# Latent attention: probabilities weighed with the values in three bursts per pair of heads

## The diff under test

`weigh` is called three times per pair in place of eight. Each call handles four consecutive chunks of the second pass: key tiles 0 and 1, key tiles 2 and 3, key tiles 4 to 7. It is called two steps behind the last chunk of its burst. `pT` has six buffers per head, taken in the order of the chunks, in place of four (two per half of the queries). The number of matmuls, exponents and transfers is as before.

```diff
-    LAST_OF = [max(n for n in range(N) if T_CHUNKS[n][0] == kt) for kt in range(TILES)]
+    BURST, KEPT = 4, 6
+    BURSTS = N // BURST
...
-        pT = [[[sb(f"pT{e}{c}{j}", [P, CHUNK]) for j in range(2)] for c in range(2)] for e in range(2)]
+        pT = [[sb(f"pT{e}{j}", [P, CHUNK]) for j in range(KEPT)] for e in range(2)]
...
-                if 0 <= k < STEPS and k % N in LAST_OF:
-                    key_tile_done(k // N, LAST_OF.index(k % N))
+                if 0 <= k < STEPS and k % BURST == BURST - 1:
+                    burst_done(k // N, k % N // BURST)
...
-            def weigh(it, kt):
-                k = it * TILES + kt
-                pe.wait_ge(exp_done, 2 * (it * N + LAST_OF[kt] + 1))
-                pe.wait_ge(selected, 2 * (k + 1))
-                if kt == 0 and it:
+            def weigh(it, burst):
+                chunks = range(burst * BURST, (burst + 1) * BURST)
+                pe.wait_ge(exp_done, 2 * (it * N + chunks[-1] + 1))
+                pe.wait_ge(selected, 2 * (it * TILES + T_CHUNKS[chunks[-1]][0] + 1))
+                if burst == 0 and it:
                     pe.wait_ge(oT_copied, it)
-                for c in range(kt // PER, 2):
+                for n in chunks:
+                    kt, c = T_CHUNKS[n]
                     at = max(kt * P - c * CHUNK, 0)
                     for e in range(2):
...
-                if k >= 2:
-                    act.wait_ge(weighed, k - 1)
+                if i >= KEPT:
+                    act.wait_ge(weighed, (i - KEPT) // BURST + 1)
```

More of the change, by code:

```diff
@@ L412, in mla_attend @@
     assert len(T_CHUNKS) == N and TILES == 2 * PER
-    LAST_OF = [max(n for n in range(N) if T_CHUNKS[n][0] == kt) for kt in range(TILES)]
+    BURST, KEPT = 4, 6
+    BURSTS = N // BURST
+    assert N % BURST == 0 and N % KEPT == 0
     LAG = N + 6
@@ L463, in own_blocks_up_to, with steps @@
             return (i // N) * TILES + sum(own_block(n) for n in range(i % N + 1))
-        def steps(seen_step, asking_step, key_tile_done, maxima_done, pair_done):
+        def steps(seen_step, asking_step, burst_done, maxima_done, pair_done):
             for i in range(STEPS + LAG + N):
@@ L560, in weigh @@
                         last = nc.tensor.matmul(o_bank[strip:strip + VD, at:CHUNK],
-                                                v_all[:, it, kt, e * VD:(e + 1) * VD], pT[e][c][k % 2][:, at:CHUNK],
+                                                v_all[:, it, kt, e * VD:(e + 1) * VD],
+                                                pT[e][(it * N + n) % KEPT][:, at:CHUNK],
                                                 start=kt == 0, stop=kt == PER * (c + 1) - 1)
@@ L626, in exponent @@
                 i = it * N + n
-                kt, c = T_CHUNKS[n]
-                k = it * TILES + kt
+                _, c = T_CHUNKS[n]
                 first, width = asking(n)
-                if k >= 2:
-                    act.wait_ge(weighed, k - 1)
+                if i >= KEPT:
+                    act.wait_ge(weighed, (i - KEPT) // BURST + 1)
                 for e in range(2):
                     act.wait_ge(t_full[e], i + 1)
-                    nc.scalar.activation(pT[e][c][k % 2][:, first - c * CHUNK:CHUNK],
+                    nc.scalar.activation(pT[e][i % KEPT][:, first - c * CHUNK:CHUNK],
                                          t_bank[(2 * i + e) % T_LANES][:, 0:width], ACT.Exp, scale=SCALE)\
@@ L642, in copy_maxima, with copy_oT @@
                 nc.scalar.copy(max_rows[it % 2][:, :], ring_bank("maxima", it)[0:2 * TILES, 0:P]).then_inc(max_copied, 1)
-            def copy_oT(it, kt):
-                if kt < TILES - 1:
+            def copy_oT(it, burst):
+                if burst < BURSTS - 1:
                     return
-                act.wait_ge(weighed, (it + 1) * TILES)
+                act.wait_ge(weighed, (it + 1) * BURSTS)
                 if it:
@@ L662, in select @@
                 for e in range(2):
-                    own = pT[e][c][(it * TILES + kt) % 2][:, at:at + P]
+                    own = pT[e][(it * N + n) % KEPT][:, at:at + P]
                     pool.wait_ge(exp_done, 2 * (it * N + n) + e + 1)
```

## The computation

```python
q = jnp.concatenate([q_content, q_rope], axis=-1)      # 16 + 32 dimensions
k = jnp.concatenate([k_content, k_rope], axis=-1)
scores = jnp.einsum('bhqd,bhkd->bhqk', q, k) * scale
scores = jnp.where(causal[None, None], scores, -jnp.inf)
attn = jax.nn.softmax(scores, axis=-1)
out = jnp.einsum('bhqk,bhkd->bhqd', attn, v)
```

## The kernel as it stood

| what | value |
|---|---|
| median of 3 runs | 4844.56 us (4841.6 to 4848.49) |
| the profiled execution | 4848.85 us, span 4847.1 us |
| TensorE matmuls (PE) busy, whole span | 4427.5 us, 91% |
| VectorE (DVE) / ScalarE (ACT) / GpSimd (POOL) busy | 65% / 55% / 39% |
| 300 to 400 us, inside the attention: PE / DVE / ACT / POOL busy | 97.47 / 59.97 / 42.56 / 16.57 us |

### Its profile

One profiled execution on the slowest core, in us unless ns is written; L12 is line 12 of the kernel. 1 busy time (PEld: TensorE's weight loads), 2 busy tenths in 40 slices (PEclk: granted clock), 3 DMA queues, 4 the chain that ended last, 5 costly groups with the idle time before them and its releaser, 6 DMA issues. The chain is left out here.

```text
span 4847.1 us, 95079 instructions
## 1 busy us (share of the span) xinstructions
PE 4427.5 (91%) x29952; PEld 2913.7 (60%) x29952; DVE 3154.7 (65%) x5591; ACT 2648.4 (55%) x7286; POOL 1908.3 (39%) x1604
## 2 busy tenths in 40 slices
PE   4689994999999999999999999999999688885999
PEld 2443333666666666666666666666666466663666
DVE  4465544777777777777777777777777466664222
ACT  1224442777767776777677767776777333332222
POOL 1001113555545555555455555554555133331000
PEclk9799997999999999999999999999999899996999
DMA  0000003111121112111211121112111200000000
GB/s 18 0 2 1 1 1 139 34 34 34 32 86 34 34 34 92 34 32 31 86 34 34 34 92 34 34 32 60 34 34 32 103 16 13 13 9 21 5 5 6
DMA packets 142249, 169.91 MB, mean 35 GB/s; under 512 B 34215, under 2 KB 123930, under 8 KB 140252
## 3 DMA queue, kind: packets, MB, share of 16 engines
q1 hardware_dynamic: 141404, 168.44, 12.2%
q0 software_dynamic: 768, 0.53, 0.0%
HBM read 99.01 MB, written 20.99 MB: 25 GB/s over the span
## 5 line engine op out<-in xcount | busy, mean ns | idle before, releaser
L1147 PE MATMUL lt_a<-lt_wqkv,lt_xsT 128*128 (+1 forms) x2304 | 1106.6, 603 | 2.6 <-ACT lt_xsT L1360 2.6
L1650 POOL TENSOR_TENSOR lt_turn_s<-lt_raw,lt_rot_s 128x512 f32<-128x512 f32 x384 | 662.1, 1745 | 1050.4 <-DVE lt_ss L1490 1050.4
L1398 ACT ACTIVATE lt_sm<-lt_sm,lt_minus_max 128x128 f32<-128x128 f32 x1536 | 594.1, 396 | 1.1
L1147 PEld LDWEIGHTS lt_a<-lt_wqkv,lt_xsT 128*128 128x128 f32 x2304 | 401.5, 191 | 312.5 <-issue 297.3
L1655 POOL TENSOR_TENSOR lt_rn<-lt_ss,lt_minus_half 128x16 f32<-128x16 f32 x192 | 560.4, 2919 | 0.0
L1147 PE MATMUL lt_o<-lt_w,lt_yT 128*128 128x341 f32 x1536 | 481.5, 457 | 16.0 <-ACT lt_yT L1419 16.0
L1368 ACT ACTIVATE lt_raw<-lt_a 128x512 f32<-128x512 f32 x384 | 228.3, 595 | 445.8 <-PE lt_a L1147 443.0
L1488 DVE TENSOR_REDUCE lt_ss<-lt_turn_s 128x16 f32<-128x1024 f32 x192 | 233.2, 1215 | 310.1 <-issue 168.3
L1147 PEld LDWEIGHTS lt_o<-lt_w,lt_yT 128*128 128x128 f32 x1536 | 287.8, 193 | 179.0 <-issue 48.5
L1147 PE MATMUL lt_o<-lt_wo,lt_oT 128*128 128x256 f32 x1536 | 347.2, 379 | 0.0
L1498 DVE TENSOR_TENSOR lt_turn_c<-lt_raw,lt_rot_c 128x1024 f32<-128x1024 f32 x192 | 335.2, 1746 | 0.0
(11 more groups left out here) (265 smaller groups left out, 8695.1 us busy)
## 6 DMA issues: line engine op xcount, KB each, us to landing
lt_v_back<-lt_v SPq DMA_DIRECT2D x192, 256.0 KB, 2.9
lt_wqkv<-in_ffn_wqkv SPq DMA_DIRECT2D x6, 3072.0 KB, 14.8
lt_xs<-tower_rows SPq DMA_DIRECT2D x192, 64.0 KB, 1.8
lt_x<-tower_rows SPq DMA_DIRECT2D x96, 128.0 KB, 2.0
tower_rows<-lt_out_tile SPq DMA_DIRECT2D x96, 128.0 KB, 1.7
lt_w<-in_ffn_w SPq DMA_DIRECT2D x6, 1364.0 KB
lt_trig<-in_trig SPq DMA_DIRECT2D x48, 128.0 KB, 2.1
lt_wo<-in_ffn_wo SPq DMA_DIRECT2D x6, 1024.0 KB, 5.6
```

The costliest lines, as they stand in the source:

```text
L1147: return nc.tensor.matmul(out, lhsT, rhs, start=start, stop=stop)
L1398: last = nc.scalar.activation(tile, tile, ACT.Exp, bias=minus_max[b][:, r, e, i:i + 1], accum_out=total[:, r, e, i:i + 1])
L1650: last = nc.gpsimd.tensor_tensor(turn_s[:, half, :, first:first + H2], raw[b][:, half, :, other:other + H2], rot_s[:, half, first:first + ...
```

## On the chip

The kernel now needs 0.58% more time.

The changed kernel takes 4874.75 us (median of 4 runs, 4869.07 to 4878.55) beside 4846.52 us for the kernel before in the same comparison: the ratio is 1.0058, 95% interval 1.0041 to 1.0076, so it is slower by 28.2 us. The profiled execution has a span of 4870.6 us, 23.5 us above the one of before.

The account below looks back on a forecast made before the run. It took SyncE's 16 transfers (11.78 us) plus the TensorE work behind them to bound each pair, the period staying about 26.2 us at full clock; 37 us of clock loss made 4882 us, range 4841 to 4900.

Parts of the forecast that it names:

- The stretch under the transfers: Turned maxima to next pair's first asking product: SyncE's 16 row transfers hold it at 11.78 us, which no TensorE reordering shortens.
- The estimate of TensorE's own work in the new order: Ahead of the first asking product: 9.0 us of work against 11.78 us for transfers, TensorE idle about 2.8 us per pair.
- The stretch behind it: First asking product to next turned maxima: gains 1.5 us of weighing, loses about as much; 14.40 becomes 14.4 to 14.6 us.
- The saving by a dropped switch: Causal attention: five of eight switches between scores and weighing go, each worth roughly 0.3 us.
- The clock: Behind the idle piece: half speed for 6.6 us costs 3.3 us, in about three quarters of the pairs, 37 us.
- The strongest way to the other side: Behind the first asking product: clock holds, stretch shrinks 0.8 us with dropped switches, giving 4833 us; chance of faster 0.10.

## Looking back

### Why the prediction was right in its direction and its total, and wrong in how it divided the loss

**The main cause.** The kernel is slower because weighing was moved from where it was free to where it counts. Each pair of heads has 16 small transfers between its turned maxima and its first asking product, and they let that stretch be no shorter than 11.8 us, before and after. The change took two of the four weighings out of it and put them behind it, where TensorE's work adds in full: 14.40 us became 15.70 us. With only the last burst called ahead of the first asking product again, the changed kernel took 4826.04 us in place of 4874.75, faster than the kernel before; nothing else in it had changed. That burst holds key tiles 4 to 7, two more than the change had moved out, which is part of why it ends below the kernel before.

**The stretch under the transfers: right.** The forecast was that reordering cannot shorten these 11.78 us; it measured 11.79 us. (The asking product that ends it belongs to the pair whose maxima were just turned; it is the next pair only as the second pass goes.) In the kernel before, TensorE's own work in it just filled it: with two transfers in place of sixteen the stretch still took 11.76 us. So the two limits lay side by side, and taking work out gained nothing. The estimate of TensorE's own work in the new order, 9.0 us, was near: the changed kernel with two transfers took 9.56 us there. The delay was thus 2.2 us per pair and not 2.8.

**The stretch behind it: the step that failed first.** The prediction let it gain two weighings (1.5 us) and lose about as much in switches and waits, 14.4 to 14.6 us, so that the period would stay at 26.2 us with the clock at full speed. The stretch measured 15.70 us and the period 27.49. The two weighings were worth 1.73 us (0.97 + 0.76), and most of the saving did not come. By the steps between starts, the weighings in it went from 2.84 us (0.55 + 0.33 + 0.98 + 0.98, key tiles 6, 7, 0, 1) to 4.10 us (2.26 + 1.84), 1.26 of the 1.30 us; the other work did not shrink. The saving by a dropped switch was set too high: four calls for key tiles 4 to 7 took 0.97 + 0.76 + 0.55 + 0.33 = 2.61 us, one call 2.26 us, which is 0.12 us for each of three switches and not 0.3. All that the change saves of TensorE's work, the effect of the six buffers included, is 0.89 us per pair (26.05 to 25.16 us, both with two transfers). Another reason is in the changed kernel's timeline of all engines (L531 is the scores, L549 the asking product, L637 the exponent):

```profile
352.79 0.60 PE L531 MATMUL ma_s<-kT_all,qT_all 64*128 64x256 f32 x4
...
353.05 1.08 ACT L637 ACTIVATE ma_pT<-ma_t 128x512 f32<-128x512 f32 x2 [3.62 <-PE ma_t L549]
353.22 1.60 PE L549 MATMUL ma_t<-qT_all,kT_all 64*128 64x512 f32 x4
...
353.69 0.29 PEld L549 LDWEIGHTS ma_t<-qT_all,kT_all 64*128 64x128 f32 x2 [0.28 <-ACT ma_pT L637]
```

The second half of this asking product needs the bank that ScalarE's exponent has just begun to empty (three banks, two per step), and its weights load only when the first of the two exponents is through. Before, a weighing of 0.55 us stood in between and covered part of that time. The product took 1.53 us up to the burst, against 1.29 us before and 0.95 us with six buffers and no bursts. The gaps at a switch between scores and weighing were counted as lost time that would go; at this product part of it was time in which TensorE has to wait for an exponent anyway. How much the other switches hide in this way was not measured.

**The clock: right in kind, far too large.** The prediction read from the last pair that an idle stretch of 2.50 us is followed by half clock, gave it 3.3 us a pair and expected it in three quarters of the pairs, 37 us. The clock did fall, in 6 of 14 stretches, and each time cost less: they lasted up to 18.04 us in place of 15.7, some 8 us in all. With an unused product filling part of the idle time the clock held at 1.00 in the trace and the kernel took 4866.9 us, still 16.5 us above the kernel before beside it. So the order of the work, not the clock, costs most. The Trainium skill, "TensorE: Matmul & The Clock Gate", section "Why this matters for your kernels", advises against long idle gaps between groups of matmuls since the clock falls behind them. The trace agrees in kind, but the gaps that were followed by a fall here, 1.55 to 2.69 us, are shorter than the one named there, and the measurement decides.

**The total.** 4882 us was forecast and 4874.75 measured, because two errors of opposite sign nearly cancelled, which is luck: some 18 us too few for the second stretch, nearly 30 too many for the clock. The strongest way to the other side needed the second stretch to shrink by 0.8 us; it grew by 1.30 us. Where TensorE alone sets the pace the change does save time: with two transfers in both kernels it took 4812.7 beside 4831.0 us.

### What to carry to other kernels

Where a second loop (transfers, here) fixes part of a period, work on the busiest engine is free inside that part, up to the length that is fixed, and costs in full outside it. Before regrouping work, mark that part in the timeline and ask of every piece on which side it ends up; one call moved across the border decided between 4875 and 4826 us. And an idle time in the record is less than the delay when the work ahead could have overlapped: 1.55 us idle were 2.23 us of delay. Two transfers in place of sixteen gave 62 us in all, since the first period and the wait of the last pair became shorter too, and the clock no longer fell.

### What the runs showed of the hardware

- Issuing small transfers is slow: 16 of 512 bytes took SyncE's queue 9.98 us, about 0.62 us each, while one lands 1.7 us (median) after its issue. Two transfers of eight rows each took 1.30 us to issue, 0.63 us (median) each, so the time went by the number of transfers here and not by their bytes. The Trainium skill, "DMA: Bandwidth & Descriptors", section "Issuing engines are not separate DMA queues", holds the time to initiate a transfer to be usually small beside the transfer. Here one issue is over a third of the 1.7 us to landing, and 16 of them in a row fill 9.98 of the 11.8 us of the stretch; the measurement decides.
- Idle stretches of like length did not always lower the clock: after 2.09 us (ahead of the product at 437.40) it stayed at 1.00, after 2.06 us (577.65) it fell to 0.50 for a time, and after 1.55 us (637.28) TensorE resumed at 0.50 and the next 16.84 us had a mean of 0.90. The other stretches behind 1.55 us had a mean of 1.00.
- Products for four strips of 17 output rows run side by side: in the kernel before, one key tile with two chunks of 512 columns for both heads (8 instructions) moves TensorE on by 0.98 us, and one with a single such chunk (4 instructions) by 0.97 us. What a second chunk adds is almost nothing, so in these weighings it is the key tiles and the columns that count, not the number of matmuls.
